# The first reconstruction of an iterative factorisation computed once for all images

### Which function is being tuned?

```python
wp = jnp.abs(w)
wp = wp / jnp.maximum(wp.sum(axis=(1, 2, 3), keepdims=True), EPS)
wt = transpose_kernel(wp, HEADS)
x = x / jnp.maximum(x.sum(axis=1, keepdims=True), EPS)
h = jnp.full((x.shape[0], cout, x.shape[2], x.shape[3]), 1.0 / cout, x.dtype)
def step(h, _):
    recon = conv2d(h, wt, HEADS)
    nu = x / jnp.maximum(recon, EPS)
    h = h * conv2d(nu, wp, HEADS)
    h = h / jnp.maximum(h.sum(axis=1, keepdims=True), EPS)
    return (h, None)
```

### Which lines change?

The reconstruction of a constant h is the same for every image, and the same constant stands in each group, so one strip `hu` of 870 columns (30 rows of 29) serves all six groups. Turn 0 reconstructs from it, and VectorE leaves the inverse of the result in `inv` rather than the quotients. In the first iteration of each half GpSimd multiplies x by `inv` (turns 0 to 3 and 100 to 103), and turns 1 to 3 and 100 to 103 have no reconstruction on TensorE, ScalarE and VectorE. Their update multiplies by the constant `start` rather than by h, so h isn't filled any more. Only h's zero columns are cleared, on VectorE, and this stands now behind the copies of the weights into `mb`. `real(m)` counts the turns with a reconstruction; the waits on the semaphores of the reconstruction count by it.

```diff
...
     M["h"] = part(128, f, at_h, IMG * IMG_H, "p (b g n) -> p b g n", b=IMG, g=G)
     M["gs"] = part(128, f, at_g, 2 * NA, "p (i n) -> p i n", i=2)
     M["ys"] = part(128, f, at_g + 2 * NA, 2 * NA, "p (i n) -> p i n", i=2)
+    M["hu"] = f[:, at_g:at_g + HN]
+    assert HN <= 4 * NA
     M["nu"] = part(128, n, 0, NUB * 2 * JB * ROW, "p (u g j w) -> p u g j w", u=NUB, g=2, j=JB)
...
+    hu = M["hu"]
     pr, pu, pz = M["pr"], M["pu"], M["pz"]
-    start = Wt["start"]
+    start = Wt["start"][:]
     y = sb("y", [128, 2, 2, NB])
+    inv = sb("inv", [128, G, NB])
     hs = sb("hs", [128, G, NA])
...
-    def fill_h(engine, b, g, upper):
+    def fill_hu(engine, upper):
 
         half, rows_in = (slice(64, 128), slice(0, JB - 1)) if upper else (slice(0, 64), slice(1, JB))
-        item = windows(h[half, b, g, :])[:, :, rows_in, :]
-        n = g.stop - g.start
-        value = start[half].rearrange("p (g j w) -> p g j w", g=1, j=1).broadcast_to([64, n, JB - 1, ROW])
+        item = hu[half].rearrange("p (j w) -> p j w", w=ROW)[:, rows_in, :]
+        value = start[half].rearrange("p (j w) -> p j w", j=1).broadcast_to([64, JB - 1, ROW])
         if engine is nc.scalar:
             return engine.activation(item, value, ACT.Copy)
         return engine.tensor_copy(item, value)
 
-    def filled(engine, m, b, k):
-
-        if isinstance(m, int) and m == 0:
-            engine.wait_ge(h_first, 1)
-            engine.wait_ge(zeros_set, 5)
+    half_now = [0]
+
+    def first(m):
+
+        return isinstance(m, int) and m % HALF < IMG
+
+    def real(m):
+
+        if not isinstance(m, int):
+            return m - (IMG - 1) - IMG * half_now[0]
+        return m - min(max(m - 1, 0), IMG - 1) - min(max(m - HALF, 0), IMG)
+
+    def nu_made(engine, m, b, k):
+
+        if first(m):
+            engine.wait_ge(first_ready, (m // HALF * IMG + b) * PAIRS + k + 1)
         else:
-            engine.wait_ge(h_lower, refills(m, b, k) - 1)
-        engine.wait_ge(h_upper, refills(m, b, k))
+            engine.wait_ge(nu_ready, real(m) * PAIRS + k + 1)
 
     def pair(k):
         return slice(2 * k, 2 * k + 2)
...
         def reload(m, b):
             if final(m) and m + IMG < TURNS:
-                sp.wait_ge(nu0_ready, PAIRS * m + PAIRS)
+                sp.wait_ge(nu0_ready, PAIRS * (real(m + 1) - 1))
                 load(b, m // HALF * IMG + b + IMG)
...
         def double(m, b, k):
             if final(m):
                 if m + IMG < TURNS:
-                    sp.wait_ge(h_lower, refills(m + IMG, b, k) - 1)
+                    sp.wait_ge(norm_ready, m * PAIRS + k + 1)
                     sp.sem_inc(doubled[b][k], 32)
                 return
             sp.wait_ge(norm_ready, m * PAIRS + k + 1)
...
         def recon(m, b, k):
-            u = m * PAIRS + k
-            wait(pe, nu_ready, u - 1)
-            if isinstance(m, int) and m % HALF < IMG:
-                filled(pe, m, b, k)
+            if isinstance(m, int) and m == 0:
+                pe.wait_ge(h_first, 1)
+                pe.wait_ge(h_upper, 1)
+                pe.wait_ge(hu_zeroed, 3)
+            elif first(m):
+                return
             else:
+                if isinstance(m, int) and m == IMG and k == 0:
+                    pe.wait_ge(zeros_set, 5)
                 pe.wait_ge(doubled[b][k], 8 * (m - b))
+            u = real(m) * PAIRS + k
+            wait(pe, nu_ready, u if isinstance(m, int) and m == IMG and k == 0 else u - 1)
 
             def moving(i, d):
                 at = (0, IA + 1, IA)[d]
-                return h[:, b, 2 * k + i, :].rearrange("p (j w) -> p j w", w=ROW)[:, 0:JB, at:at + IA]
+                item = hu[:] if first(m) else h[:, b, 2 * k + i, :]
+                return item.rearrange("p (j w) -> p j w", w=ROW)[:, 0:JB, at:at + IA]
             conv(pr[(b * PAIRS + k) % 2][:, :, 0:NB].rearrange("p g (j i) -> p g j i", i=IA),
                  lambda i: ma[:, 2 * k + i, MID, :], lambda i: ma[:, 2 * k + i, SIDES, :], moving, recon_full)
 
         def update(m, b, k):
             u = m * PAIRS + k
+            if isinstance(m, int) and m == 0 and k == 0:
+                pe.wait_ge(zeros_set, 2)
             pe.wait_ge(fan_ready, 2 * u + 2)
             wait(pe, update_used, G // PAIRS * u)
...
         def recon(m, b, k):
-            u = m * PAIRS + k
+            if first(m) and m > 0:
+                return
+            u = real(m) * PAIRS + k
...
         def fan(m, b, k):
 
-            act.wait_ge(nu_ready, m * PAIRS + k + 1)
+            nu_made(act, m, b, k)
             v = nu[:, (b * PAIRS + k) % NUB]
...
-        fill_h(nc.scalar, 0, slice(0, G), False).then_inc(h_first, 1)
+        fill_hu(nc.scalar, False).then_inc(h_first, 1)
         for k in range(PAIRS):
             recon(0, 0, k)
             if k > 0:
...
         P = nc.gpsimd
 
         def recon(m, b, k):
-            if isinstance(m, int) and m % HALF < IMG and k == 0:
-                pool.wait_ge(x_loaded[b], LOADS * (m // HALF + 1))
-            pool.wait_ge(y_ready, m * PAIRS + k + 1)
-            P.tensor_tensor(nu[:, (b * PAIRS + k) % NUB, :, :, 0:IA],
-                            x[:, b, pair(k)].rearrange("p g (j i) -> p g j i", i=IA),
-                            y[:, (b * PAIRS + k) % 2].rearrange("p g (j i) -> p g j i", i=IA), ALU.mult)\
+            to = nu[:, (b * PAIRS + k) % NUB, :, :, 0:IA]
+            of = x[:, b, pair(k)].rearrange("p g (j i) -> p g j i", i=IA)
+            if first(m):
+                if k == 0:
+                    pool.wait_ge(x_loaded[b], LOADS * (m // HALF + 1))
+                pool.wait_ge(nu_ready, k + 1)
+                wait(pool, update_full, m * PAIRS + k + 1 - NUB)
+                P.tensor_tensor(to, of, inv[:, pair(k)].rearrange("p g (j i) -> p g j i", i=IA), ALU.mult)\
+                    .then_inc(first_ready, 1)
+                return
+            pool.wait_ge(y_ready, real(m) * PAIRS + k + 1)
+            P.tensor_tensor(to, of, y[:, (b * PAIRS + k) % 2].rearrange("p g (j i) -> p g j i", i=IA), ALU.mult)\
                 .then_inc(nu0_ready, 1)
 
         def total(m, b, last):
...
                 to = windows(gs[:, 0:1])
                 P.tensor_tensor(to, to, rows(b, slice(4 + i, 5 + i)), ALU.add).then_inc(gs_step, 1)
 
-        def renew(m, b, k):
-
-            if final(m) and m + IMG < TURNS:
-                n = refills(m + IMG, b, k)
-                pool.wait_ge(norm_ready, m * PAIRS + k + 1)
-
-                pool.wait_ge(nu0_ready, (m + 3) * PAIRS + k + 1)
-                if k == PAIRS - 1:
-                    pool.wait_ge(gs_step, 4 * (m + 2) + 2)
-                fill_h(P, b, pair(k), True).then_inc(h_upper, 1)
-                pool.wait_ge(h_upper, n)
-
         def step(m, b, k):
             if k == 0:
                 turn(total, m, b, -1, True)
...
             turn(recon, m, b, 1, k)
             if k == PAIRS - 1:
                 total(m, b, False)
-            turn(renew, m, b, -2, k)
-            if isinstance(m, int) and m < IMG - 2 and k == 1:
-                pool.wait_ge(nu0_ready, (m + 1) * PAIRS + k + 1)
-                fill_h(P, m + 2, slice(0, G), True).then_inc(h_upper, 1)
-                pool.wait_ge(h_upper, m + 3)
-
-        for b in range(2):
-            fill_h(P, b, slice(0, G), True).then_inc(h_upper, 1)
-        pool.wait_ge(h_upper, 2)
+
+        fill_hu(P, True).then_inc(h_upper, 1)
         for k in range(PAIRS):
             recon(0, 0, k)
         slots(pool, step)
...
         V = nc.vector
 
         def recon(m, b, k):
-            u = m * PAIRS + k
+            if first(m) and m > 0:
+                return
+            u = real(m) * PAIRS + k
             i = (b * PAIRS + k) % 2
             v = nu[:, (b * PAIRS + k) % NUB, :, :, 0:IA]
             dve.wait_ge(y_ready, u + 1)
...
             V.scalar_tensor_tensor(out=p, in0=p, scalar=EPS, in1=y[:, i],
                                    op0=ALU.max, op1=ALU.mult).then_inc(t_ready, 1)
             dve.wait_ge(t_ready, u + 1)
-            dve.wait_ge(nu0_ready, u + 1)
-
-            V.scalar_tensor_tensor(out=v, in0=p.rearrange("p g (j i) -> p g j i", i=IA), scalar=2.0, in1=v, op0=ALU.subtract, op1=ALU.mult,
-                                   reverse0=True).then_inc(nu_ready, 1)
+            if first(m):
+                V.scalar_tensor_tensor(out=inv[:, pair(k)], in0=p, scalar=2.0, in1=y[:, i], op0=ALU.subtract,
+                                       op1=ALU.mult, reverse0=True).then_inc(nu_ready, 1)
+                return
+            dve.wait_ge(nu0_ready, u + 1 - PAIRS)
+            V.scalar_tensor_tensor(out=v, in0=p.rearrange("p g (j i) -> p g j i", i=IA), scalar=2.0, in1=v,
+                                   op0=ALU.subtract, op1=ALU.mult, reverse0=True).then_inc(nu_ready, 1)
 
         def update(m, b, k):
             dve.wait_ge(update_full, m * PAIRS + k + 1)
             for i in range(2):
                 item = rows(b, pair(k))[:, i]
```

(44 more changed lines are left out.)

### What does the profiler show before the change?

One profiled execution on the slowest core, in us unless ns is written; L12 is line 12 of the kernel. 1 busy time (PEld: TensorE's weight loads), 2 busy tenths in 40 slices (PEclk: granted clock), 3 DMA queues, 4 the chain that ended last, 5 costly groups with the idle time before them and its releaser, 6 DMA issues.

```text
span 4970.8 us, 71638 instructions
## 1 busy us (share of the span) xinstructions
PE 4766.6 (96%) x23730; PEld 2245.2 (45%) x23730; DVE 3499.0 (70%) x4721; ACT 4007.0 (81%) x5029; POOL 2658.7 (53%) x1844
## 2 busy tenths in 40 slices
PE   5999999879999999999999899999999999999999
PEld 3444444424444444444444344444444444444444
DVE  6777777657777777777777677777777777777654
ACT  2677767668888888888888778888888888888565
POOL 0444444345665656666565666665566666556332
PEclk8999999989999999999999999999999999999999
DMA  2111111034454455545455645545554544555431
GB/s 53 42 45 39 39 39 30 20 60 70 73 75 73 74 75 75 74 74 75 73 74 75 97 72 75 74 73 75 75 75 73 75 74 73 75 75 93 106 78 57
DMA packets 2194311, 338.63 MB, mean 68 GB/s; under 512 B 2176289, under 2 KB 2188865, under 8 KB 2188865
## 3 DMA queue, kind: packets, MB, share of 16 engines
q1 hardware_dynamic: 2190032, 317.68, 40.0%
q10 hardware_dynamic: 4208, 20.07, 1.5%
HBM read 49.74 MB, written 39.22 MB: 18 GB/s over the span
## 4 chain that ended last, share of the span: by engine, by line
PE 72%; DVE 2%; POOL 2%; ACT 1%; issue 1%; DMA 1%; SPq 0%; POOLq 0%; DVEq 0%
PE pu L1078 16%; PE pu L1083 16%; PE pr L1078 16%; PE pr L1083 16%; PE pz L1116 3%; PE pr L1433 2%; PE pz L1439 1%; PE pu L1439 1%; PE pr L1444 1%; DVE field L1541 1%; POOL quotients L1185 1%; DMA field<-field 0%; POOL field L962 0%; DVE field L962 0%; PE pz L1448 0%
## 5 line engine op out<-in xcount | busy, mean ns | idle before, releaser
L1185 POOL TENSOR_TENSOR quotients<-field,y 128x812 f32<-128x812 f32 x600 | 1158.2, 1930 | 1314.7 <-ACT y L1141 1308.5
L1078 PE MATMUL pu<-quotients,mb 128*64 128x406 f32 x4800 | 963.1, 515 | 17.1 <-DVE field L1263 15.8
L1263 DVE TENSOR_TENSOR field<-field,pu 128x406 f32<-128x406 f32 x1200 | 638.9, 574 | 478.0 <-PE pu L1083 460.8
L1078 PE MATMUL pr<-field,ma 128*64 128x406 f32 x4800 | 946.1, 508 | 22.2 <-DVE quotients L1256 7.7
L1083 PE MATMUL pu<-quotients,mb 128*64 128x406 f32 x4800 | 960.5, 513 | 0.0
L1083 PE MATMUL pr<-field,ma 128*64 128x406 f32 x4800 | 943.8, 507 | 0.0
L1256 DVE SCALAR_TENSOR_TENSOR quotients<-pr,quotients 128x812 f32<-128x812 f32 x600 | 602.6, 1004 | 469.7 <-POOL quotients L1185 468.5
L1137 ACT ACTIVATE y<-pr,cst 128x812 f32<-128x812 f32 x600 | 559.1, 932 | 317.3 <-PE pr L1083 317.3
L1251 DVE SCALAR_TENSOR_TENSOR pr<-pr,y 128x812 f32<-128x812 f32 x600 | 602.6, 1004 | 8.4 <-ACT y L1141 8.4
L1078 PEld LDWEIGHTS pu<-quotients,mb 128*64 128x64 f32 x4800 | 392.9, 135 | 463.9 <-issue 432.2
L1078 PEld LDWEIGHTS pr<-field,ma 128*64 128x64 f32 x4800 | 387.1, 135 | 472.3 <-issue 423.4
(11 more groups left out here) (182 smaller groups left out, 5129.4 us busy)
## 6 DMA issues: line engine op xcount, KB each, us to landing
field<-field SPq DMA_DIRECT2D x1152, 210.2 KB, 4.9
xb_scratch<-xp SPq DMA_DIRECT2D x8, 1218.0 KB, 10.2
field<-xb_scratch SPq DMA_DIRECT2D x64, 152.2 KB, 7.1
field<-ha_scratch SPq DMA_DIRECT2D x8, 1218.0 KB, 12.3
xin<-in_x ACTq DMA_DIRECT2D x8, 1176.0 KB, 7.7
x<-in_x SPq DMA_DIRECT2D x8, 1176.0 KB, 9.1
x_scratch<-x SPq DMA_DIRECT2D x8, 1176.0 KB, 5.6
field<-x_scratch SPq DMA_DIRECT2D x8, 1176.0 KB, 8.2
```

The source lines that it names most:

```text
L1078: nc.tensor.matmul(banks[half, i], middle(i)[:, half], moving(i, 0), start=True, stop=True, skip_group_check=True)
L1185: P.tensor_tensor(nu[:, (b * PAIRS + k) % NUB, :, :, 0:IA], x[:, b, pair(k)].rearrange("p g (j i) -> p g j i", i=IA), y[:, (b * PAIRS + k) ...
L1263: V.tensor_tensor(item, item, pu[:, i, 0:NA].rearrange("p (j w) -> p j w", w=ROW), ALU.mult).then_inc(update_used, 1)
```

### How fast was the old version?

| | |
|---|---|
| time, median of three runs | 4967.68 us (4959.86 to 4971.79) |
| profiled execution, its time | 4972.57 us |
| profiled execution, its span | 4970.8 us |
| busy: TensorE, ScalarE, VectorE, GpSimd | 96%, 81%, 70%, 53% |
| chain that ended last: TensorE's share | 72% |
| mean granted clock of TensorE | 0.976 of full |
| GpSimd, product with x (L1185) | 600 times, 1930 ns each |
| GpSimd, sums over groups (L1195, L1198, L1206) | 1967 ns, 902 ns and twice 984 ns in a turn |
| GpSimd, fill of h in the second half (L962) | 12 times, 2378 ns each (median) |
| VectorE, normalisation (L1292) | 576 times, 991 ns each |

### What was predicted before the run?

The prediction took TensorE to bound the steady loop, and update banks and hs to limit the shortened turns. Savings of 31 us at the start and 24 us in the middle sum to 55 us, taken as 51: 4917 us, range 4899 to 4938.

### Faster or slower?

The edit saved 1.0% of the run time.

The changed kernel took 4916.89 us (median of 4 runs, 4915.33 to 4920.91) against 4966.25 us before: 49 us less, ratio 0.990, 95% interval 0.9887 to 0.9912. The profiled execution took 4920.91 us, its span is 4918.9 us, 51.9 us less than the span before.

What follows compares the result with a forecast made beforehand.

Steps and rivals of the forecast that it cites:

- Fewer than 17.3 - 8.3 us are gained from a turn, since the update has one set of banks: Turns without reconstruction: updates wait for VectorE's two multiplications, so a turn takes 12.2 us, not 9 us.
- the pair: Pair of groups in a turn without reconstruction: about 2.8 + 1.15 + 0.1 us.
- The start saves 31 us: Loop's start: three turns of 12.2 us and one of 17.3 us end at 1121 us, before near 1152 us.
- Fills of about 5 us on VectorE: Loop's start: fills of h on VectorE make about 5 us of the 31 us saved.
- x lands at 1063.3 us either way: Loop's start: the load of x ends at 1063.3 us in both kernels; first update can begin near 1067 us.
- In the middle the one buffer hs holds three turns at 18 to 19 us each, whatever TensorE saves: Middle, three turns after the one at 2792.9 us: each normalisation into hs waits for the store before; 18 to 19 us.
- The store: Middle: the store from hs lands 11.2 us after the last multiplication.
- Three pairs: Middle, turns that normalise into hs: some 7 us for three pairs, beside the wait for the store.
- Then come 12.2 and 17.3 us, 24 us saved: Middle's last two turns: 12.2 and 17.3 us, ending near 2900 us instead of 2924 us; 24 us saved.
- With 70% duty TensorE falls to the low clock, and the kernel ends near 4985 us: Shortened turns, strongest way to slower (slower: 0.03): eight matmuls take 2.97 us, each turn 20 us and more; end near 4985 us.

Runs made afterwards that it cites:

- the four experiments: Kernel before without fills of h: 4933.33 us; changed kernel with fills put back: 4926.64 us, with second hs buffer: 4895.99 us, with two sets of update banks: 4904.64 us.
- the last two runs: Changed kernel with h's zero columns cleared ahead of the weight copies again: 4915.26 us; the changed kernel again, unaltered: 4907.77 us.

### Why was the prediction right, and which of its steps missed?

Forecast were 4917 us, in a range from 4899 to 4938 us, faster with a chance of 0.93. Measured were 4916.89 us. That it fits to the microsecond is luck: 55 us were added up, 31 at the start of the loop and 24 in the middle between the halves, and 4 us were taken off for waits on x and on copies. The start gave 5.2 us less than its term, for other reasons than these waits, and the 4 us covered it. The medians lie 49.4 us apart, and the spans of the two profiled executions 51.9 us.

**The main cause.** Two short stretches carry the gain. From the first load of x to the sum over channels of the third turn the kernel lost 25.8 us; around the middle, from the first sum of the last iteration of a half over the next seven turns, it lost 25.6 us; nothing else moved by more than 2.0 us.

At the start the parts roughly add up. Counted back from the changed kernel, the fills of h put back cost 8.9 us, the reconstructions put back 15.7 us (in a run without fills), h's zero columns cleared early again 3.1 us: 27.7 us for the 25.8 us, while one and the same kernel differs by 1.7 us here. The fills on VectorE stood in TensorE's way twice, with 5.43 and 5.82 us.

In the middle they don't add up. The fills alone gave 25.0 us there, the reconstructions alone 22.8 us, both 25.6 us. Four turns of an image's last iteration put their result into the one buffer hs, and each waits for the store of the turn before. Such a cycle of three multiplications and a store took 24.2 to 25.2 us before and 17.4 to 19.1 us after. With the fills alone gone it took 18.0 and 17.5 us, with the reconstructions alone gone 16.9 and 19.6 us. Before, the three multiplications stood in a ring between GpSimd and VectorE (product, quotient, multiplication into hs, fill), 6.48 us for a pair, where TensorE needs 5.6 us for a pair. That either removal opens this ring is read from the chain of waits and fits both runs; it wasn't tested in another way. What binds the middle of the changed kernel is hs: with a second buffer the turns fell to 12.8 us and the stretch by another 15.6 us. With the reconstructions kept, TensorE's own turn of 17.4 us is nearly as long as the cycle through hs.

**Step by step.**

- "Fewer than 17.3 - 8.3 us are gained from a turn, since the update has one set of banks": right. A shortened turn was forecast at 12.2 us and took 12.84 us. The term that was too small is the pair, 4.05 us for 4.28 us: sixteen matmuls that start after a wait stand with 1.62 + 1.42 us in the chain rather than 2.8 us. With the updates alternating between two sets of banks the turn fell to 9.1 us, which shows the cause.
- "The start saves 31 us": mis-sized, 25.8 us. The first update began 1.3 us later than forecast (1068.3 us), and the first three turns took 40.6 us rather than 36.6 us: 16.1, 12.8 and 11.6 us. In the first turn VectorE finished the third pair's inverse before it came to the first multiplications, and the next update then ran in part at the low clock (2.97 + 1.72 us for its sixteen matmuls instead of 1.62 + 1.42 us). The low clock there is partly chance: in a second execution of the same kernel this update ran at full clock, and the start took 68.9 us instead of 70.6 us.
- "Fills of about 5 us on VectorE" at the start: too low. Two fills stood in the chain before, 11.25 us together. The sum doesn't suffer, as it was made from the ends of the turns.
- "x lands at 1063.3 us either way": nearly (1064.3 us). That the rest of the start has room under this load wasn't said, and isn't so. With h's zero columns cleared ahead of the copies of the weights again, the first multiplications came 3.1 us later and the load left the chain. So the small third part of the change carries some 3 of the 25.8 us.
- "In the middle the one buffer hs holds three turns at 18 to 19 us each, whatever TensorE saves": right, and the second buffer shows it. TensorE's turns took 19.7, 18.8 and 18.1 us. The two terms of a turn missed in opposite directions. The store was put at 11.2 us and took 8.9 to 9.3 us: the 11.2 us are the longest of three in the kernel before (10.3 to 11.3 us), and a fill of 1.7 us stood between the multiplication and that store. Three pairs were put at 7 us and took 8.5 to 9.8 us.
- "Then come 12.2 and 17.3 us, 24 us saved": nearly. The two turns took 13.1 and 17.4 us, and from the turn that the forecast starts from to the end of the last one 24.2 us were saved. In the turn of 13.1 us TensorE waits 1.5 us for the copy of h for the first reconstruction after the middle, which was issued behind the last store in SyncE's queue and landed at 2854.2 us; with the second buffer this wait was as long (1.6 us).
- "With 70% duty TensorE falls to the low clock, and the kernel ends near 4985 us": this happened in pieces only. Behind a wait of 3.8 us in the middle a group of eight matmuls took 2.97 us, and the granted clock was 0.84 from 2800 to 2820 us. At the start the groups behind VectorE's multiplications took 1.62 us, and the granted clock was 1.00 from 1080 to 1100 us. In the low pieces eight matmuls take 2.97 us where they take 1.37 us at full clock, as in this row of the chain before:

```profile
2908.76 1.37 PE pr L1083 x8
```

The two durations stand at 2.2 to 1, which fits TensorE's two levels, 1.2 and 2.4 GHz. The Trainium skill ("TensorE: Matmul & The Clock Gate", Part 1, What's actually happening) also states two states of the clock, 1.2 GHz and 2.4 GHz; by the two durations the trace agrees, roughly.

What the prediction didn't ask is which of its two removals did the work in the middle. From the rows of the kernel before, 24 fills and four turns' reconstructions both looked like causes of 20 us and more, and both were; pricing them one after the other would have given their gain twice.

The Trainium skill ("TensorE: Matmul & The Clock Gate", Part 1, HAM oscillation) reports of another kernel that double buffering in PSUM gave no further gain. That isn't carried over to here: with alternating banks these turns fell from 12.8 to 9.1 us.

### What carries over to other kernels?

When work is taken away from a bound engine in a short stretch, ask at once what it was hiding: here the multiplications that read the one set of banks, and the store of a single buffer. Look for rings that run through two engines' queues in order; each member that is removed opens the ring, so two removals that look independent can bring the gain only once. And read a cycle that is to stay (multiplication, store, next multiplication) without the parts that the change removes, in more than one of its turns.

### What did the runs show of the hardware that was not expected?

The same first layer, which no kernel here touches, took different times. The loop began at 1049.4 and 1049.3 us in the two kernels of the comparison, at 1044.2 to 1045.1 us in the four experiments on one chip, and at 1040.3 and 1036.2 us in the last two runs, on another chip; the changed kernel itself gave 1049.3 and 1036.2 us. In the stretch from 200 to 300 us the granted clock was 0.91 in the first of these two executions and 0.95 in the second, from 700 to 800 us 0.95 and 0.97. The clock goes along with the difference; whether it is the cause, and what of it is the chip, stays open. With it goes part of the comparison: the change was worth 49 us in the comparison and 58 us on the chip of the last two runs (4966.26 to 4907.77 us), and there is no trace of the kernel before from there. Differences of 10 us and less between these kernels are therefore read from marks inside the loop.
